# Attention and a 1x1 mixing layer in one kernel: two x parts split at the period's boundary, three buffers of full-precision exponentials, and one V tile moved to the head of the period

### Which function is being tuned?

```python
xf = x.reshape(b, c, n)
q = einsum('oc,bcn->bon', wq, xf) + bq[:, None]
k = einsum('oc,bcn->bon', wk, xf) + bk[:, None]
v = einsum('oc,bcn->bon', wv, xf) + bv[:, None]
attn = softmax(einsum('bci,bcj->bij', q, k), axis=-1)
out = einsum('bcj,bij->bci', v, attn)
y = (einsum('oc,bcn->bon', wo, out) + bo[:, None]).reshape(b, c, h, w) + x
# layer 1: every group of 128 channels times wc[group] (128 x 128), then
z = gelu(y + mixed(y), approximate=False)
```

### What does the change do?

The sizes are CT = 4 parts of x per chunk, CHUNKS = 8, PAIRS = 16. On TensorE one V tile goes ahead of values(0), one ahead of scores(2), the others behind the values of pairs 2 and 3; `sum_broadcast` goes behind `layer2(3)`. ScalarE splits parts 0 and 1 of the next chunk between the `layer2` activations at the boundary, GpSimd takes their low halves before the subtractions of the new period. `odd_nat` has three buffers instead of two, the sums over it lag by five pairs instead of three, and three of them come after the last subtraction. GELU results go to `odd_nat[:, 2]` and `max_sb[:, 1]` instead of to `x_raw`, and the x of the first eight chunks comes to `layer2` through a copy in DRAM into `xs_hi`. ScalarE makes the first whole exponential ahead of the second high half; VectorE does `max_columns` ahead of `total`.

```diff
 # tensors, constants
+    NATS = 3
+    x0_dram = nc.dram_tensor("x0_scratch", [CHUNKS, P, CT, QC], fp32, kind="Internal").ap()
-        y_buf = [x_raw[:, 0, :], x_raw[:, 1, :], stage_hi[:, :].bitcast(fp32), stage_lo[:, :].bitcast(fp32)]
-        odd_nat = sb("odd_nat", [P, 2, QC])
+        odd_nat = sb("odd_nat", [P, NATS, QC])
+        y_buf = [odd_nat[:, 2, :], max_sb[:, 1, :], stage_hi[:, :].bitcast(fp32), stage_lo[:, :].bitcast(fp32)]
-        V_AT = 2
+        V_AHEAD_VALUES = (0,)
+        V_AHEAD_SCORES = (1,)
+        V_LATE = {3: (2,), 4: (3,)}
+        XS_HI_AT = 2
+        XS_EDGE = 2
-        NAT_LAG = 3
+        NAT_LAG = 5
 # SyncE
...
+                if m < CHUNKS:
+                    sp.wait_ge(x0_copied, 16 * (m + 1))
+                    sp.dma_start(xs_hi[:, c, :].bitcast(fp32), x0_dram[m, :, c, :]).then_inc(xy_loaded[c], 16)
+                    return
...
+            def load_xk(g, parts):
                 n = g + CHUNKS
+                if g:
                     sp.wait_ge(vx_ready, n)
+                    sp.wait_ge(xs_lo_done, CT * (n - 1) + max(parts) + 1)
+                for c in parts:
                     sp.dma_start(x_raw[:, c, :], x_part(n, c)).then_inc(xk_loaded[c], 16)
...
 # TensorE, period
-                    if project and p == V_AT:
-                        for c in range(CT):
-                            pe.wait_ge(xk_loaded[c], 16 * (g + 1))
-                        pe.wait_ge(q_lo_done, n)
-                        if y:
-                            pe.wait_ge(y_saved, START + CT * (g - 1))
-                        project_v(0, x_raw, w_ps)
+                    if project and p == 2:
+                        for k in V_AHEAD_SCORES:
+                            project_v(k, x_raw, w_ps)
...
                         scores(p, g + 1)
                     if p:
+                        if project and p == 1:
+                            for c in range(CT):
+                                pe.wait_ge(xk_loaded[c], 16 * (g + 1))
+                            pe.wait_ge(q_lo_done, n)
+                            if y:
+                                pe.wait_ge(y_saved, START + CT * (g - 1))
+                            for k in V_AHEAD_VALUES:
+                                project_v(k, x_raw, w_ps)
...
                         values(p - 1, g)
-                    if project and V_AT < p < V_AT + PT:
-                        project_v(p - V_AT, x_raw, w_ps)
+                    if project and p in V_LATE:
+                        for k in V_LATE[p]:
+                            project_v(k, x_raw, w_ps)
...
                 if ahead:
                     max_broadcast(g + 1)
-                sum_broadcast(g)
                 if y:
...
                     layer2(3, raw, y_ps[3])
+                sum_broadcast(g)
 # ScalarE
                     act.activation(even_hi[:, 0, :], s_sb[:, 0, 0, :], ACT.Exp)
+                    exp_tile(0, 0, 0, g, first)
...
+            def split_edge(c, g):
+                act.wait_ge(xk_loaded[c], 16 * (g + 2))
+                act.wait_ge(xs_spilled, 32 * (g + 1))
+                split_x(c, x_raw)
...
                 if y:
+                    act.wait_ge(natsum_done, CHUNKS * (g + 1) - 2)
                     for c in range(CT - 1):
+                        if c == 1:
+                            act.wait_ge(max_folded, g + 2)
                         layer2(c, g - 1, y_buf[c], y_ps[c], not project)
+                        if edge and c < XS_EDGE:
+                            split_edge(c, g)
 # GpSimd, period
+                if project and not first:
+                    for c in range(XS_EDGE):
+                        split_x(c, n, x_raw)
                 pool.wait_ge(maxb_saved, g + 1)
...
-                native_sum(LAST - 2, g)
-                native_sum(LAST, g)
+                for p in (LAST - 4, LAST - 2, LAST):
+                    native_sum(p, g)
 # VectorE, period
                     fold_max(g + 1)
-                total(g)
                 if ahead:
                     max_columns(g + 1)
+                total(g)
                 split_sum(g)
```

More of the change, by code:

```diff
@@ L110, in attention_conv_kernel @@
         max_all = sb("max_all", [P, QC])
+        y_buf = [odd_nat[:, 2, :], max_sb[:, 1, :], stage_hi[:, :].bitcast(fp32), stage_lo[:, :].bitcast(fp32)]
+        y_buf_tail = [x_raw[:, 0, :], x_raw[:, 1, :], y_buf[2], y_buf[3]]
         sum_sb = sb("sum_sb", [P, QC])
@@ L158, in attention_conv_kernel @@
         xs_spilled = sem("xs_spilled")
+        x0_copied = sem("x0_copied")
         m_split_hi = sem("m_split_hi")
@@ L213, in attention_conv_kernel @@
         Q_OUT_AT = 13
-        Y_LOAD_AT = 10
         XS_OUT_AT = 9
@@ L310, in load_xs @@
                     sp.wait_ge(y_ready, CT * (m - 1) + c + 1)
+                if m < CHUNKS:
+                    sp.wait_ge(x0_copied, 16 * (m + 1))
+                    sp.dma_start(xs_hi[:, c, :].bitcast(fp32), x0_dram[m, :, c, :]).then_inc(xy_loaded[c], 16)
+                    return
                 sp.dma_start(xs_hi[:, c, :].bitcast(fp32), xs_dram[0][m, :, c, :]).then_inc(xy_loaded[c], 16)
                 sp.dma_start(xs_lo[:, c, :].bitcast(fp32), xs_dram[1][m, :, c, :]).then_inc(xy_loaded[c], 16)
-            def load_xk_part(g, c):
+            def load_xk(g, parts):
                 n = g + CHUNKS
[L317 to L321, removed]
-                    sp.wait_ge(vx_ready, n)
[L323 to L328, removed]
-                for c in range(CT):
-                    if g == 1:
-                        sp.wait_ge(vx_ready, n)
-                        sp.wait_ge(xs_lo_done, CT * (n - 1) + c + 1)
-                    sp.dma_start(x_raw[:, c, :], x_part(n, c)).then_inc(xk_loaded[c], 16)
[L335 to L341, removed]
+                if g:
+                    sp.wait_ge(vx_ready, n)
+                    sp.wait_ge(xs_lo_done, CT * (n - 1) + max(parts) + 1)
+                for c in parts:
+                    sp.dma_start(x_raw[:, c, :], x_part(n, c)).then_inc(xk_loaded[c], 16)
             def store(m, c, of):
@@ L352, in period @@
                 n = g + CHUNKS
-                if g < 2:
-                    load_xk(g)
+                if g < CHUNKS:
+                    sp.dma_start(x0_dram[g], x_v[:, 0, :, g * QC:(g + 1) * QC]).then_inc(x0_copied, 16)
                 if t == 0 and g:
@@ L359, in period @@
                 for p in range(PAIRS):
-                    if 0 < g <= CHUNKS and p == Y_LOAD_AT:
-                        load_xy(g - 1)
-                    if g > CHUNKS and project and p in XS_IN_AT:
+                    if g and project and p in XS_IN_AT:
                         for c in XS_IN_AT[p]:
@@ L373, in period @@
                         spill_xs(n)
+                        if g < G - CHUNKS - 1:
+                            load_xk(g + 1, range(XS_EDGE))
                     if project and p == Q_OUT_AT:
@@ L385, in period @@
                     sp.dma_start(x_last_lo.bitcast(fp32), xs_dram[1][g]).then_inc(x_last_loaded, 16)
[L386 to L389, removed]
+                y_of = y_buf if g < G - 1 else y_buf_tail
+                if g < G - CHUNKS - 1:
+                    load_xk(g + 1, range(XS_EDGE, CT))
                 if g:
-                    store(g - 1, 0, y_buf[0])
+                    store(g - 1, 0, y_of[0])
                 if g + 2 < G:
@@ L394, in period @@
                 if g:
[L395 to L407, removed]
+                    for c in range(1, CT):
+                        store(g - 1, c, y_of[c])
             def load_weights(i, w):
@@ L436, in _ @@
                     load_first(CHUNKS - 1)
+                    load_xk(0, range(CT))
                 spill_q(n)
@@ L529, in values @@
                     pe.wait_ge(expn_done, CHUNKS * g + p // 2 + 1)
-                    mm = pe.matmul(pv_ps[:, :], v_nat[:, p // 2, :], odd_nat[:, p // 2 % 2, :], start=False,
+                    mm = pe.matmul(pv_ps[:, :], v_nat[:, p // 2, :], odd_nat[:, p // 2 % NATS, :], start=False,
                                    stop=(p == LAST))
@@ L535, in layer2 @@
                 if raw:
-                    pe.matmul(to, M_nat[:, c, :], x_raw[:, c, :], start=True, stop=False)
+                    pe.matmul(to, M_nat[:, c, :], xs_hi[:, c, :].bitcast(fp32), start=True, stop=False)
                 else:
@@ L766, in exp_hi, with exp_tile @@
                     act.activation(odd_hi[:, :], s_sb[:, p, 0, :], ACT.Exp)
+            def exp_tile(p, i, h, g, first):
+                if not first or i >= 2:
+                    act.wait_ge(sums_done, TILES * g + i - 1)
+                elif i == 0:
+                    act.wait_ge(v_lo_done, CHUNKS)
+                    act.wait_ge(q_lo_done, CHUNKS)
+                act.activation(p_ps[:, i % 2, :], s_sb[:, p, h, :], ACT.Exp).then_inc(exps_done, 1)
             def exp_whole(p, g, first):
                 for i, h in tiles(p):
[L770 to L775, removed]
-                if p % 2:
```

(51 more changed lines are left out.)

### What did one profiled run look like?

One profiled execution on the slowest core, in us unless ns is written; L12 is line 12 of the kernel. 1 busy time (PEld: TensorE's weight loads), 2 busy tenths in 40 slices (PEclk: granted clock), 3 DMA queues, 4 the chain that ended last, 5 costly groups with the idle time before them and its releaser, 6 DMA issues.

```text
span 2105.6 us, 31713 instructions
## 1 busy us (share of the span) xinstructions
PE 2048.8 (97%) x8908; PEld 1553.3 (74%) x8908; DVE 1827.8 (87%) x2397; ACT 1774.0 (84%) x2622; POOL 1711.1 (81%) x959
## 2 busy tenths in 40 slices
PE   8999999999999999999999999999999999999997
PEld 7877777777777777777777777777777776777764
DVE  3378889888888888888988898888898999999997
ACT  4477889888889888889888888888888888888886
POOL 3378888988889888889887789888889888888884
PEclk9999999999999999999999999999999999999999
DMA  5212332324553334443456432344454422222212
GB/s 185 81 56 93 130 138 88 120 77 150 197 192 107 111 117 150 158 145 106 145 184 204 159 126 99 102 158 149 163 171 160 152 70 70 70 70 70 70 42 98
DMA packets 130661, 259.51 MB, mean 123 GB/s; under 512 B 15024, under 2 KB 34480, under 8 KB 124208
## 3 DMA queue, kind: packets, MB, share of 16 engines
q1 hardware_dynamic: 130608, 258.80, 37.1%
HBM read 134.22 MB, written 124.52 MB: 123 GB/s over the span
## 4 chain that ended last, share of the span: by engine, by line
PE 71%; DVE 12%; issue 9%; ACT 5%; DMA 2%; POOL 1%; SPq 1%; ACTq 0%; DVEq 0%; POOLq 0%
PE s_ps L479 8%; PE s_ps L480 8%; PE s_ps L481 8%; PE pv_ps L530 7%; PE pv_ps L479 6%; PE pv_ps L480 6%; PE pv_ps L481 6%; DVE sum_sb L1049 4%; PE w_ps L510 4%; PE w_ps L479 3%; PE w_ps L481 3%; PE w_ps L480 3%; DVE max_sb L1026 3%; DVE even_lo L1041 3%; PE s_ps L552 1%
## 5 line engine op out<-in xcount | busy, mean ns | idle before, releaser
L928 POOL TENSOR_TENSOR s_sb<-s_sb,max_all 128x1024 f32<-128x1024 f32 x474 | 1136.0, 2418 | 0.0
L1026 DVE TENSOR_TENSOR max_sb<-s_ps,max_sb 128x1024 f32<-128x1024 f32 x480 | 583.1, 1215 | 36.7 <-ACT s_sb L744 30.2
L744 ACT ACTIVATE s_sb<-s_ps 128x1024 f32<-128x1024 f32 x512 | 526.2, 1028 | 91.0 <-PE s_ps L481 38.3
L1049 DVE TENSOR_TENSOR sum_sb<-p_ps,sum_sb 128x512 f32<-128x512 f32 x736 | 499.2, 678 | 0.0
L479 PE MATMUL s_ps<-q_hi,k_lo 128*128 128x512 f32 x1024 | 487.0, 476 | 10.2 <-DVE max_sb L1023 5.3
L775 ACT ACTIVATE p_ps<-s_sb 128x512 f32<-128x512 f32 x768 | 435.7, 592 | 1.7 <-DVE sum_sb L1049 1.7
L481 PE MATMUL s_ps<-q_hi,k_hi 128*128 128x512 f32 x1024 | 402.7, 393 | 0.0
L480 PE MATMUL s_ps<-q_lo,k_hi 128*128 128x512 f32 x1024 | 402.5, 393 | 0.0
L1041 DVE TENSOR_TENSOR even_lo<-p_ps,even_hi 128x512 fp32r<-128x512 f32 x512 | 348.7, 681 | 59.5 <-ACT p_ps L775 59.4
L914 POOL TENSOR_TENSOR rsum_all<-odd_nat,rsum_all 128x512 f32<-128x512 f32 x224 | 294.9, 1316 | 106.8 <-ACT odd_nat L779 106.8
L479 PEld LDWEIGHTS s_ps<-q_hi,k_lo 128*128 128x128 f32 x1024 | 192.6, 188 | 109.4 <-issue 36.2
(11 more groups left out here) (175 smaller groups left out, 3191.7 us busy)
## 6 DMA issues: line engine op xcount, KB each, us to landing
x_raw<-in_x_dram SPq DMA_DIRECT2D x128, 256.0 KB, 5.4
xs_hi_scratch<-xs_hi SPq DMA_DIRECT2D x24, 1024.0 KB, 4.4
xs_lo_scratch<-xs_lo SPq DMA_DIRECT2D x24, 1024.0 KB, 7.2
xs_hi<-xs_hi_scratch SPq DMA_DIRECT2D x92, 256.0 KB, 4.9
xs_lo<-xs_lo_scratch SPq DMA_DIRECT2D x92, 256.0 KB, 5.8
out_dram<-x_raw SPq DMA_DIRECT2D x62, 256.0 KB, 3.5
q_hi_scratch<-stage_hi SPq DMA_DIRECT2D x31, 256.0 KB, 2.2
q_lo_scratch<-stage_lo SPq DMA_DIRECT2D x31, 256.0 KB, 2.6
```

What stands on the lines that cost most here:

```text
L744: act.activation(s_sb[:, p, :, :], s_ps[:, p % 2, :, :], ACT.Copy).then_inc(s_saved, 1)
L928: pool.tensor_tensor(s_sb[:, p, :, :], s_sb[:, p, :, :], max_all[:, None, :].broadcast_to([P, 2, QC]), ALU.subtract)\
L1026: dve.tensor_tensor(max_sb[:, :, :], s_ps[:, p % 2, :, :], max_sb[:, :, :], ALU.max)\
L1049: dve.tensor_tensor(sum_sb[:, :], p_ps[:, i % 2, :], sum_sb[:, :], ALU.add)\
```

### How long did it take before?

| | us |
|---|---|
| median of 3 runs | 2107.22 (2106.04 to 2109.79) |
| the profiled execution | 2107.38 |
| its span in the trace | 2105.6 |
| TensorE busy | 2048.8 (97%) |
| VectorE busy | 1827.8 (87%) |
| ScalarE busy | 1774.0 (84%) |
| GpSimd busy | 1711.1 (81%) |

### What was expected?

The prediction took TensorE to bound the periods, with VectorE's chain setting the pace in the seven without projection. Its terms summed as 2107.2 - 22 + 22 + 2 - 1 = 2108 us, range 2091 to 2119.

### Did it help?

Run time went up by 0.55%.

| | before | after |
|---|---|---|
| median of 5 runs, us | 2107.22 | 2118.11 (2116.2 to 2122.33) |
| the profiled execution, us | 2107.38 | 2121.45 |
| its span in the trace, us | 2105.6 | 2119.6 |
| TensorE busy, us | 2048.8 | 2049.2 |
| VectorE busy, us | 1827.8 | 1851.6 |

The ratio is 1.0055, 95% interval 1.0044 to 1.0067: the change makes the kernel 11 us slower. TensorE's busy time is the same to 0.4 us; what grew is what it waits for.

A forecast was written before the change was run, and what follows sets the result against it.

The forecast's parts named there:

- within 0.2%: Whole kernel: the case of no measurable difference in time, chance 0.36.
- moving the splits of x only relieves ScalarE and GpSimd: Inside the period: TensorE does not wait on these engines except at the head, so the relief is priced at nothing.
- The V tile's gain of 22 us: Between scores(1) and values(0): a V tile covers waits for even_lo and restarts, 23 periods x 0.97 us.
- the late broadcast's cost of 22 us: Behind layer2(3): sum_broadcast 1.40 us later makes scores(1) wait, 0.95 us with restart, in 23 projecting periods.
- The wait for the reciprocal: At scores(1): the reciprocal ends at 1013.69, TensorE arrives at 1012.89 and stands about 0.85 us.
- the step that TensorE alone sets the time of a period: Between 320 and 1590 us: TensorE bounds the periods, so only its waits at the head, 8.4 us for even_lo, count.
- The cancelling: At the head of 23 projecting periods: V tile's 22 us gain and late broadcast's 22 us loss cancel.
- The other side that the prediction named: At scores(1): it reaches the wait later, the reciprocal nearly done; most V tile gain stays, 2092 us. No separate chance.
- The seven periods without projection: No V tile to move; VectorE's chain sets the pace, its first subtraction moves 0.3 us: 2 us more.
- The head of the program: Start of the kernel: V and its loads come earlier, giving about 1 us back.

The follow-up runs named there:

- the six later kernels: Changed kernel with broadcast early, 2139.05 us; splits inside period, 2108.02; both, 2126.08; both, total first, 2106.99; GpSimd's splits alone inside, 2107.17; that, broadcast early, total first, 2090.1.

### Why was the prediction right on the time and wrong on the cost of the splits?

The kernel took 2118.1 us where 2108 were predicted, with a range of 2091 to 2119. It was slower by 0.55%, the case given the smallest of three chances (0.29); "within 0.2%" had been the likeliest. That the time lies within the range, by 0.9 us, is luck: the cost that made it was not in the sum.

**The main cause, which the prediction priced at nothing.** It said that moving the splits of x only relieves ScalarE and GpSimd. In the changed kernel GpSimd computes the low halves of two x parts (2.7 to 3.1 us) right at the boundary of two periods, where VectorE sums up and splits the softmax sum in three steps that read only SBUF. The CAST among them grew from 0.42 us to 1.29 at 21 boundaries, the addition and the subtraction from 0.68 and 0.69 to up to 1.63 and 1.81 at some. The sum came so late that TensorE waited 9.2 us for it, at eight boundaries. Behind the six longest of these waits the period lasts 64.8 to 65.4 us instead of 63.5, together 9.4 us. With these two GpSimd operations alone put back into the period the kernel took 2107.2 us (ratio to before 1.0002): they are the 11 us (at six of the eight boundaries the last of the three steps is held up by the GpSimd subtraction that follows the two, the others by the two themselves). The Trainium skill, "SBUF — State Buffer", section "SBUF: two separate sides", says that VectorE and GpSimd share a pair of SBUF ports which one instruction holds to its end, against a VectorE operation with two SBUF inputs or in a two-port mode; the trace agrees: VectorE's addition with a PSUM operand takes 0.68 to 0.69 us in all 736 cases, and the steps on SBUF alone are held up beside a busy GpSimd.

**The V tile's gain of 22 us and the late broadcast's cost of 22 us.** The prediction expected one V tile, moved ahead of the values of the first pair, to cover TensorE's waits there, and the broadcast of the sum, now behind the last `layer2` part, to make the scores of the next pair wait for the reciprocal. The two were to cancel. Without the GpSimd splits at the boundary the changed kernel does take 2107.2 us, as before. The wait for the reciprocal came as forecast: 0.6 us of idle time at a boundary where 0.80 follows from the prediction's own numbers (it wrote 0.85), 16.4 us in 28 waits, with a restart behind each, against 22 us forecast with the restarts. It came in periods without projection too, where none was forecast.

But each term rests on the step that TensorE alone sets the time of a period, and that step fails. With the early broadcast, the splits in the period and the V tile moved, TensorE went without a wait from the scores of pair 1 to the end of the V tile (3.65 us for what took 4.71), and the kernel still took 2107.0 us: the V tile, with all of the change that was left beside it, gained nothing measurable (0.6 us), where 22 were forecast. ScalarE works from the first exponential to the V copy without a wait, VectorE waits for it, and TensorE gives back at the values of pair 6 what it won at pair 1 (the scores of pair 7 start 0.9 us earlier than in the kernel before, those of pair 8 at the same time). When ScalarE was relieved there of two activations (1.04 us a period) and nothing else was changed, the kernel took 2090.1 us. So the relief of ScalarE, priced at nothing, is what lets the V tile pay. With it, the late broadcast together with the new order of VectorE's steps costs 17 us (2107.2 against 2090.1). The cancelling was right, then, but at 17 us each and for a reason that the prediction did not give: in the first half of a period TensorE and ScalarE bind at nearly the same time, and a gain on one is kept only with one on the other. The profile before had shown this. In the same stretch there ScalarE is busy for 20.34 of 21.00 us (the fourth of the busy times below) and waits for nobody, though its share of the whole span is 84%:

```profile
1012.30:1033.30 21.00, 20.55 (x101) 16.17 (x100) 18.79 (x25) 20.34 (x33) 21.00 (x12) 1.00 0.23 74
```

**The other side that the prediction named**, 2092 us if the scores of pair 1 arrive late at their wait, did not come: TensorE waits for the reciprocal at 28 of 31 boundaries.

**The small terms.** The seven periods without projection were to cost 2 us more, from 0.3 us each for which the prediction gives no row; they last 56.6 us, before 56.7. The head of the program was to give 1 us back; in the profiled execution TensorE's broadcast of the maximum at the second boundary begins at 181.24 us instead of 178.81, and in the profiles of the six later kernels, with the same early V tile and loads, at 178.9 to 181.3: the head gained in none of them. The order of `total` and `max_columns`, not priced at all, is worth 19 us when the broadcast is early (2126.1 against 2107.0 us); it hides behind `layer2(3)` when the broadcast is late and GpSimd's splits are away.

What stays open: what the third buffer and the later sums on GpSimd bring by themselves, and whether `total` ahead of `max_columns` would have kept VectorE's steps clear of GpSimd's splits in the changed kernel; neither was tried. In two of the eight cases of a late sum the wait for GpSimd's last sum set off the delay, in six a DMA did; why that DMA was late was not followed.

### What carries over to other kernels?

Before work is moved into an idle stretch of GpSimd, look at what VectorE does in that stretch: here operations that read only SBUF took two to three times as long, and as they stood on a chain the idle stretch was not free. An engine that is at 97% need not be the only one that sets the pace: look, stage by stage, for a second engine without any wait, and reckon with a gain on the first being waited away until that one is relieved too. And try the parts of a bundle apart: here 11 us of loss and 17 us of gain lay in pieces of one change.

### What did the runs show of the hardware?

A 128x512 CAST from float32 to fp32r within SBUF takes 0.42 us on VectorE alone and 1.28 to 1.31 us when it starts beside a GpSimd subtraction of the same size (1.30 us). It is held back rather than slowed in proportion: at one boundary GpSimd's first split began at 1076.92 and took 1.27 us, and the CAST, begun at 1077.19, ended at 1078.48, 0.3 us behind the split. The additions that take one operand from PSUM keep their 0.68 us. Which of the two starts first decides who is held up: VectorE's subtraction within SBUF took 0.69 us at the thirteen boundaries where it began 0.2 to 0.4 us ahead of GpSimd's, and 1.63 to 1.81 us at the six where it began up to 0.37 us behind it. GpSimd is held up in turn: its subtraction went from 1.30 us to at most 1.78.
